# A state-space mixer turned to channels on the partitions, with the cross term as a third block of decayed scores

## The diff under test

From the mixing on, channels are on the partitions. `mix` uses xc (64 channels of one head) as the stationary operand and three decayed blocks as the moving one, the third for block 0 on block 1, and accumulates; `mix_off`, `exp_rc`, `scale_x` and `turn_y` go. z is computed with channels on the partitions. The sum of squares is squares on ACT, two additions on POOL and a product with a column of ones. The taps read the projection from PSUM instead of a padded copy. ACT loads two function tables a round where it loaded four (L514, L537, L577, L581). All step lists are new. Cut to its core:

```diff
 # TensorE
+            def in_z(b):
+                    pe.wait_ge(s_xt, b.ago(1).count(1, 1))
+                for m in range(MI):
+                    for k in range(KD):
+                        last = split3(pe, ps_z[:, m, :], pair(w_hi, w_lo, slice(None), k, ...), pair(xT_hi, xT_lo, ...), ...)
             def cumulate(b):
-                pe.matmul(ps_cum, l_dt[:, b.par, :, :].rearrange("p r n -> p (r n)"), upto, start=True, stop=True
+                pe.matmul(ps_cum, l_dt[:, :, :].rearrange("p r n -> p (r n)"), both_ways, start=True, stop=True
...
             def mix(b):
+                pe.wait_ge(s_mt, b.count(NB, NB))
...
+                for m in range(MI):
+                    for c in range(NT):
+                        for a in range(2):
+                            h = 2 * m + a
+                            last = pe.matmul(ps_y[HD * a:HD * a + HD, m, P * c:L], x_t[:, c, HD * h:HD * h + HD],
+                                             mt[:, h, 2 * P * c:2 * P + P * c], start=(c == 0), stop=(c == NT - 1))
+            def squares_sum(b):
+                pe.wait_ge(s_add, b.count(2, 2))
+                for c in range(NT):
+                    last = pe.matmul(ps_ss[:, c:c + 1], s_all[:, P * c:P * c + P], one_col[:, :], start=True, stop=True)
-                (in_x, 0), (cumulate, 1), (turn_y, 2), (turn_x, 1), (in_bc, 0), (scores, 1), (decay(0), 1),
-                (out, 2), (decay(1), 1), (in_z, 0), (step_size, 0), (mix, 1), (mix_off, 1)])
+                (in_x(0), 0), (scores, 1), (decay(0), 1), (in_x(1), 0), (decay(1), 1), (in_bc, 0), (step_size, 0),
+                (decay(2), 1), (out(0), 2), (turn_x, 1), (out(1), 2), (squares_sum, 2), (in_z, 0), (cumulate, 0),
+                (mix, 1)], spare=2)
 # ScalarE
-                act.activation(xc_pad[:, :, D_CONV - 1:], ps_xc, ACT.Copy).then_inc(s_pad, 1)
+            def normalise(b):
+                for c in range(NT):
+                    act.activation(x1_t[:, b.par, c, :], res[:, c, :], ACT.Identity,
+                                   bias=nm[:, c:c + 1], scale=rstd[:, c:c + 1]).then_inc(s_x1, 1)
             def squares(b):
+                act.activation(sq[:, :, :], y[:, b.par, :, :], ACT.Square).then_inc(s_sq, 1)
             def silu_z(b):
+                act.preload_act_table_set(SILU_SET)
             def silu_conv(b):
+                act.preload_act_table_set(LOG_EXP_SET)
-                (keys_high, 2), (cum_high, 1), (x_high_next, 0), (y_high, 2), (take_xc, 0), (take_bc, 0), (exp_rc, 1),
-                (exp_decay(0), 1), (take_x, 1), (squares, 2), (exp_decay(1), 1), (silu_z, 0), (silu_conv, 0),
-                (softplus, 0)], spare=2)
+                (exp_decay(0), 1), (y_high, 2), (exp_decay(1), 1), (conv_first, 0), (exp_decay(2), 1), (softplus, 0),
+                (normalise, 3), (squares, 2), (take_bc, 0), (take_x, 1), (x_high_next, 0), (take_sums, 2),
+                (keys_high, 1), (silu_z, 0), (cum_high, 0), (silu_conv, 0)], spare=2)
 # VectorE
-                            dve.scalar_tensor_tensor(out=conv[:, m, :], in0=xc_pad[:, m, k:k + L],
+                        dve.scalar_tensor_tensor(out=conv[:, m, by:L], in0=ps_xc[:, m, 0:L - by],
-                                             in1=g_m[:, 2 * c, :].unsqueeze(1).to_broadcast([P, H, P]),
+                                             in1=ps_g[:, j, :].unsqueeze(1).to_broadcast([P, H, P]),
+            def join(b):
+                    dve.tensor_tensor(ps_y[at], ps_y[at], xd[at], ALU.add).then_inc(s_t1, 1)
+                    dve.tensor_tensor(y[:, b.par, at], ps_y[:, at], zs[:, b.par, at], ALU.mult).then_inc(s_y, 1)
-                (keys_low, 2), (cum_parts, 1), (y_low, 2), (mask_g, 1), (normalise, 3), (taps(0, 1), 0), (weigh(0), 1),
-                (taps(1, 2), 0), (weigh(1), 1), (taps(2, 3), 0), (bias_dt, 0), (add_d, 1), (prep_once, 0),
-                (residual, 2), (log_decay, 0)], spare=2)
+                (join, 2), (residual, 3), (mask_g, 1), (weigh(0), 1), (negate, 3), (weigh(1), 1), (taps(0), 0),
+                (weigh(2), 1), (bias_dt, 0), (taps(1), 0), (log_decay, 0), (taps(2), 0), (cum_parts, 0), (prep_once, 0),
+                (keys_low, 2)], spare=2)
 # GpSimd
+            def add_squares(b):
+                pool.tensor_tensor(s_pair[:, :, :], sq[:, 0:2, :], sq[:, 2:4, :], ALU.add).then_inc(s_add, 1)
+                pool.tensor_tensor(s_all[:, :], s_pair[:, 0, :], s_pair[:, 1, :], ALU.add).then_inc(s_add, 1)
-                (x_low_next, 0), (spread_cum, 1), (inv_rms, 2), (scale_x, 1), (join, 1), (inv_std, 2)], spare=2)
+                (skip, 1), (y_low, 2), (inv_std, 3), (add_squares, 2), (x_low_next, 0), (inv_rms, 2), (spread_cum, 0)],
+                spare=2)
```

More of the change, by code:

```diff
@@ L127, in mixer_phase @@
     MI = DI // P
+    NB = 3
+    ROWS = 4 * NT * H
     C_Z, C_X, C_BC, C_DT = 0, DI, 2 * DI, 2 * DI + 2 * N_STATE
@@ L236, in mixer_phase @@
         s_x1_out = following.s_x1_out
[L238 to L250, removed]
+        s_xc, s_z, s_bc, s_small, s_g, s_E, s_T, s_out, s_Y, s_ss, s_cum = (
+            sem(n) for n in ("xc", "z", "bc", "small", "g", "E", "T", "out", "Y", "ss", "cum"))
+        s_tap, s_sq, s_yhi, s_zs, s_bcc, s_exp, s_xt, s_sx, s_dex, s_dln, s_xhi, s_chi, s_ms, s_x1 = (
+            sem(n) for n in ("tap", "sq", "yhi", "zs", "bcc", "exp", "xt", "sx", "dex", "dln", "xhi", "chi", "ms", "x1"))
+        s_conv, s_v, s_na, s_gm, s_mt, s_sp, s_l, s_res, s_st, s_mv, s_nm, s_t1, s_y, s_sel, s_wn, s_to_s = (
+            sem(n) for n in ("conv", "v", "na", "gm", "mt", "sp", "l", "res", "st", "mv", "nm", "t1", "y", "sel", "wn",
+                             "to_s"))
+        s_xlo, s_xd, s_lm, s_ylo, s_add, s_ri, s_ve, s_rs = (
+            sem(n) for n in ("xlo", "xd", "lm", "ylo", "add", "ri", "ve", "rs"))
         N_LOADS = 9
-        W_PARTS = (slice(C_X, C_X + DI), slice(C_Z, C_Z + DI), slice(C_BC, C_DT))
+        W_PARTS = (slice(C_X, C_X + DI), slice(C_BC, C_DT), slice(C_Z, C_Z + DI))
         block = ctx.enter_context(nc.Block())
@@ L320, in pair @@
                 return hi[at], lo[at]
[L322 to L337, removed]
@@ L339, in in_z, with in_x, run @@
-            def in_z(b):
+            def in_x(half):
+                def run(b):
+                    if half == 0:
+                        if b.before(1):
+                            pe.wait_ge(s_wprep, 1)
+                        pe.wait_ge(s_xhi, b.count(1, 1))
+                        pe.wait_ge(s_xlo, b.count(1, 1))
+                    if not b.before(1):
+                        pe.wait_ge(s_conv, b.ago(1).count(12, 10 + 2 * half))
+                    for m in (2 * half, 2 * half + 1):
+                        for k in range(KD):
+                            last = split3(pe, ps_xc[:, m, :],
+                                          pair(w_hi, w_lo, slice(None), k, slice(C_X + P * m, C_X + P * m + P)),
+                                          pair(xT_hi, xT_lo, slice(None), b.par, k), k == 0, k == KD - 1)
+                    last.then_inc(s_xc, 1)
+                return run
@@ L341, in in_z, with in_bc @@
+            def in_bc(b):
                 if b.before(1):
                     pe.wait_ge(s_wprep, 2)
[L343 to L359, removed]
+                if not b.before(2):
+                    pe.wait_ge(s_y, b.ago(2).count(2, 1))
                 for k in range(KD):
@@ L365, in step_size @@
             def step_size(b):
-                if not b.before(1):
-                    pe.wait_ge(s_rc, b.ago(1).count(1, 1))
+                if not b.before(2):
+                    pe.wait_ge(s_y, b.ago(2).count(2, 2))
                 for c in range(NT):
@@ L373, in step_size, with cumulate @@
                 last.then_inc(s_small, 1)
+            def in_z(b):
+                if b.before(1):
+                    pe.wait_ge(s_wprep, 3)
+                if not b.before(1):
+                    pe.wait_ge(s_xt, b.ago(1).count(1, 1))
+                for m in range(MI):
+                    for k in range(KD):
+                        last = split3(pe, ps_z[:, m, :],
+                                      pair(w_hi, w_lo, slice(None), k, slice(C_Z + P * m, C_Z + P * m + P)),
+                                      pair(xT_hi, xT_lo, slice(None), b.par, k), k == 0, k == KD - 1)
+                last.then_inc(s_z, 1)
+            def cumulate(b):
+                if b.before(1):
+                    pe.wait_ge(s_load, 16 * N_LOADS)
+                pe.wait_ge(s_l, b.count(1, 1))
+                if not b.before(1):
+                    pe.wait_ge(s_mt, b.ago(1).count(NB, NB))
+                if not b.before(2):
+                    pe.wait_ge(s_ms, b.ago(2).count(1, 1))
+                pe.matmul(ps_cum, l_dt[:, :, :].rearrange("p r n -> p (r n)"), both_ways, start=True, stop=True
+                          ).then_inc(s_cum, 1)
             def scores(b):
@@ L381, in scores, with decay @@
```

(250 more changed lines are left out.)

218 lines of the change are left out of this document (82 added, 136 removed).

## What the kernel has to compute

```python
z, xc, Bm, C, dtm = split(x @ in_proj_w.T, [512, 512, 8, 64, 8])   # widths
dt = softplus(Bm + dt_bias)
xc = silu(causal_conv4(xc, conv_w, conv_b))          # 4 taps, per channel
a  = exp(-exp(A_log) * dt)                           # per token and head
h_t = a_t * h_(t-1) + B_t * xc_t                     # B is C's slice, C is the last 64 columns as laid out
y   = h_t . C_t + xc * D_param
y   = rms_norm(y * silu(z), norm_w) @ out_proj_w.T
x1  = layernorm(x + y)
```

## Where the time went without the edit

| what | value |
|---|---|
| median of three runs (range) | 2327.06 us (2324.75 to 2331.25) |
| span of the profiled execution | 2326.5 us (its own time is among the three runs) |
| busy over the span: PE, DVE, ACT, POOL | 92%, 74%, 62%, 49% |
| mixer | about the first 750 us, 32 rounds |
| one round (second `decay` to second `decay`) | 400.23 to 423.39 us: 23.2 us |
| TensorE in that round: in_x, 24 matmuls of 256 columns (first 12 of them are one half) | 408.81 to 411.65, pitch 0.118 us |
| in_z, 12 matmuls of 512 columns | 400.69 to 403.48 |
| scores on B and C; one `decay` | 415.80 to 416.64; 423.39 to 423.86 |
| out, 24 matmuls of 256 columns | 418.95 to 423.39, pitch 0.118 us, in its middle 0.213 us |
| four conv_first-like activations (L494) on ACT | 1.93 us together |
| `bias_dt` (two), exp and ln of softplus | 0.16, 0.17, 0.21, 0.22 us |

### One profiled run, no edit

One profiled execution on the slowest core, in us unless ns is written; L12 is line 12 of the kernel. 1 busy time (PEld: TensorE's weight loads), 2 busy tenths in 40 slices (PEclk: granted clock), 3 DMA queues, 4 the chain that ended last, 5 costly groups with the idle time before them and its releaser, 6 DMA issues. The chain is left out here.

```text
span 2326.5 us, 53128 instructions
## 1 busy us (share of the span) xinstructions
PE 2146.5 (92%) x15740; PEld 1915.3 (82%) x15741; DVE 1713.8 (74%) x4450; ACT 1443.8 (62%) x3032; POOL 1150.5 (49%) x1376
## 2 busy tenths in 40 slices
PE   6989999898987897999999999999995999999968
PEld 5878888787876786888888888888885999999934
DVE  6877777777876324677776777767765999999956
ACT  6777777777775433666666666666662555555525
POOL 2556565555655001234343443433433777777767
PEclk9999999999998899999999999999997999999955
DMA  5443443434340353232222222222215877777558
GB/s 191 173 160 129 145 147 131 158 116 160 114 159 23 140 201 119 70 99 75 72 76 70 82 69 73 75 71 82 68 46 182 263 254 255 261 264 253 199 170 287
DMA packets 178776, 330.44 MB, mean 142 GB/s; under 512 B 26300, under 2 KB 52932, under 8 KB 178692
## 3 DMA queue, kind: packets, MB, share of 16 engines
q1 hardware_dynamic: 165732, 293.75, 38.2%
q0 software_dynamic: 12960, 35.67, 4.1%
HBM read 176.20 MB, written 153.15 MB: 142 GB/s over the span
## 5 line engine op out<-in xcount | busy, mean ns | idle before, releaser
L1604 ACT ACTIVATE b_wk_f<-b_ps_s,b_nmx 128x77 f32<-128x77 f32 x1024 | 233.6, 347 | 16.9 <-DVE b_nmx L1650 16.9
L620 DVE SCALAR_TENSOR_TENSOR a_conv<-a_xc_pad,a_cw,a_conv 128x256 f32<-128x256 f32 x384 | 219.5, 633 | 1.1 <-ACT a_conv L494 1.1
L1612 ACT ACTIVATE b_pT<-b_ps_pT 77x1024 f32<-77x1024 f32 x128 | 130.7, 1021 | 141.2 <-PE b_ps_pT L1510 141.1
L2071 ACT ACTIVATE c_hid<-c_ps_h,c_b_c 128x256 f32<-128x256 f32 x284 | 111.3, 475 | 161.2 <-PE c_ps_h L114 159.2
L2200 POOL DMA_INDIRECT made_scratch<-c_o_s,c_to x142 | 162.1, 1142 | 88.2 <-issue 45.7
L1875 POOL DMA_INDIRECT sent_scratch<-b_x_t,b_pos x128 | 128.5, 1004 | 141.9 <-DVE b_x_t L1746 102.0
L1666 DVE TENSOR_TENSOR k_wk_lo<-b_ps_oT,k_wk_lo 128x512 fp32r<-128x512 f32 x128 | 88.0, 688 | 130.4 <-ACT k_wk_lo L1618 105.1
L1595 ACT ACTIVATE b_qT<-b_ps_q,b_bq_s 128x256 f32<-128x256 f32 x256 | 107.5, 472 | 105.5 <-PE b_ps_q L114 104.3
L1891 POOL CAST w<-k_c_f 128x256 f32 (+1 forms) x32 | 15.0, 469 | 318.4 <-DMA k_c_f<-in_c_w 318.4
L112 PE MATMUL c_ps_o<-w,c_h_hi 128*128 x568 | 162.3, 286 | 5.5 <-DVE c_h_lo L2105 5.4
L113 PE MATMUL c_ps_o<-w,c_h_hi 128*128 x568 | 161.3, 284 | 0.0
(11 more groups left out here) (314 smaller groups left out, 7772.0 us busy)
## 6 DMA issues: line engine op xcount, KB each, us to landing
sent_scratch<-r_none SPq DMA_DIRECT2D x90, 780.0 KB, 6.1
b_wq_hi<-parts_scratch SPq DMA_DIRECT2D x18, 1024.0 KB
b_wq_lo<-parts_scratch SPq DMA_DIRECT2D x18, 1024.0 KB
k_wk_hi<-parts_scratch SPq DMA_DIRECT2D x18, 1024.0 KB
k_wk_lo<-parts_scratch SPq DMA_DIRECT2D x17, 1024.0 KB
d_got<-made_scratch SPq DMA_DIRECT2D x32, 512.0 KB, 4.9
keys_scratch<-k_k_s SPq DMA_DIRECT2D x8, 1232.0 KB, 4.7
b_kz<-keys_scratch SPq DMA_DIRECT2D x64, 154.0 KB, 2.8
```

Source lines behind the costliest of these rows:

```text
L620: dve.scalar_tensor_tensor(out=conv[:, m, :], in0=xc_pad[:, m, k:k + L], scalar=cw[:, m, k:k + 1], in1=conv[:, m, :], op0=ALU.mult, op1=AL ...
L1604: last = act.activation(pe_[:, u.par, c, :], s_scores[:, c // (C // GM), c % (C // GM), :], ACT.Exp, bias=nmx[:, u.par, c:c + 1])
L1612: act.activation(pT[:, u.par, :, :], ps_pT[0:LK, :, :], ACT.Copy).then_inc(s_pTc, 1)
L2071: last = act.activation(hid[:, t.par, T * m:T * m + T], ps_h[t.par][:, m // 2, T * (m % 2):T * (m % 2) + T], ACT.Gelu, bias=b1_c[:, head.p ...
```

## Measured

The kernel now needs 5.2% more time.

| | before | after |
|---|---|---|
| median | 2329.15 us (4 runs) | 2448.75 us (4 runs, 2447.86 to 2456.96) |
| ratio to before, 95% interval | | 1.0524 (1.0506 to 1.0541) |
| span of the profiled execution | 2326.5 us | 2447.3 us |
| busy PE, DVE, ACT, POOL over the span | 92, 74, 62, 49% | 87, 68, 57, 45% |
| one round of the mixer | 23.2 us | 27.2 us (decay(2) at 400.85 and 428.07) |

The account below looks back on a forecast made before the run. One loop through the mixer's new step lists was to set the round: its terms sum to 21.7 us, plus 0.7 for TensorE's clock, 22.4 us, 0.8 less than before; 26 us over 32 rounds gives 2300 us (2245 to 2350).

Parts of the forecast that it names:

- the clock's price: In the mixer, TensorE idles over 3 us ahead of the sum of squares; its clock may then drop, costing 0.7 us.
- one loop through the new lists: In the mixer, one dependency loop through the new step lists across the engines sets the round, at 21.7 us.
- The loop's length: Mixer steps from the end of one mix through the next mix sum to 21.7 us, before 0.7 for the clock.
- the leg of 2.2 us: In the mixer's loop: third weighing about 1.3 us, then bias and softplus 0.9, as bias_dt stands behind that weighing.
- The forecast's case for a slower kernel: Wait for the sum of squares leaves in_z at 0.213 us a matmul: 2.3 us lost, kernel 2353 us; slower, chance 0.26.
- The gain: A mixer round falls from 23.2 to 22.4 us, 0.8 less; over 32 rounds 26 us.
- The operations' prices: Costs in the mixer's loop: exponentials 1.0 us each, four first taps 1.9, squares 1.0, two POOL additions 2.0.
- the first leg: From the end of mix: half in_x, scores, decay, half in_x, decay on TensorE, 4.6 us, join alongside.
- cumulate with the mix: At the end of the mixer's loop: cumulate 0.4 us, then mix 3.4 us for 32 passes.
- two table loads fewer: On ACT in the mixer: frees 2.6 us, a third exponential takes back 1.0, but ACT isn't the bound.

## Review

### Why the prediction was wrong

The kernel was forecast at 2300 us (2245 to 2350) and took 2448.75, 5.2% more than before. The main cause: in the new step lists softplus stands ahead of squares on ScalarE and waits there for VectorE, so TensorE waits 5.9 us a round for the sum of squares, and after that wait its clock is low (granted 0.51 of full speed over the 6.2 us behind it). With softplus alone moved behind the eviction of the turned xc, the kernel took 2252 us, 0.968 of before; a round lost 6.8 us in the mean, 4.4 of them from the wait and 2.4 from the sum of squares and in_z behind it. The forecast had softplus on this path too, but put the way to it too short and the clock's price too low.

- That one loop through the new lists sets the round, and not any engine's work, was forecast and held: TensorE was busy for 150 of 200 us, after 182 before, and moving one step in a list gave 196 us. The rest of the change is no loss: with that step moved it is 3.2% faster than the kernel before.
- The loop's length was forecast at 21.7 us, with 0.7 more for the clock, and is 27.2. Leg by leg, from one round of the changed kernel's timeline:

| leg of the loop | forecast us | measured us |
|---|---|---|
| end of mix to the second exponential's start | 4.6 | 5.2 |
| second exponential, four first taps, third exponential | 3.9 | 3.75 |
| third weighing, bias, softplus | 2.2 | 4.7 |
| normalise, squares | 1.9 | 1.9 |
| two additions on POOL | 2.0 | 2.15 |
| sum of squares | 0.4 | 0.9 |
| in_z | 2.9 | 5.4 |
| cumulate, mix | 3.8 | 3.2 |

- The first wrong step is the leg of 2.2 us, which assumed that VectorE does the third weighing as soon as the third exponential ends. VectorE was late by 2.7 us: it had waited 1.73 us ahead of the second weighing for negate, whose input POOL makes only behind y's low part, and then had the second weighing and the first taps to do. No term of the forecast stood for this wait. With negate alone moved behind bias_dt the third weighing came 0.5 us behind the third exponential, this leg took 2.5 us in a round of its trace, and the kernel took 2377 us, 72 less.
- The second is the clock's price, put at 0.7 us a round. It was 2.5 us in in_z and 0.5 in the sum of squares. With TensorE's wait filled by 36 products that nothing reads, in_z took 3.0 us, the sum of squares 0.5 and the kernel 2379 us. The forecast's case for a slower kernel named this mechanism at 2.3 us a round and 2353 us; that size was right for in_z, though its total lacked the late VectorE. The error was to count it as the less likely case when the same forecast already had TensorE idle for over 3 us. Part of the price goes with a wait longer than that: with negate moved TensorE waited 3.6 us in the mean, and in_z took 4.3 to 4.6 us in 21 of 27 rounds, still 1.2 us or more above its fast time.
- The gain was reckoned against one round of 23.2 us, which is among the longer ones of the kernel before: its rounds run from 21.5 to 23.7 us, 22.7 in the mean. A round of 22.4 us would have gained 0.3 us and not 0.8, about 10 us in all where the forecast had 26.
- The operations' prices were sound. Exponentials, taps, squares and additions came within 0.15 us a leg. Two errors cancelled, by luck: the first leg took 0.6 us more than forecast, and cumulate with the mix, whose two channel halves overlap, 0.6 us less.
- That two table loads fewer would not matter because ScalarE isn't the bound fits what was measured: its busy time fell from 17.4 to 15.1 us a round, and the kernel was slower. No run put the loads back.

The Trainium skill, "TensorE: Matmul & The Clock Gate", Part 1, has the array's clock at 1.2 or 2.4 GHz, the lower one after idling. This case's traces agree: 0.213 us a matmul behind the wait of 5.9 us, about 0.12 with the wait filled.

### What to carry to other kernels

Where engines run fixed step lists, price a new order as a loop and put every step into it that stands ahead of the next link in that engine's list, with what that step waits for: a 0.2 us operation (softplus, negate) held up 1 us ones. A step whose input is late and whose result is wanted late, as softplus here, belongs behind those whose input is ready. And when the sum shows TensorE idle for several microseconds, take the slow clock behind the wait as the expected case.

### What the runs showed of the hardware

- Taps that read PSUM and SBUF took 0.47 us each (0.46 to 0.48), where those with two SBUF inputs took 0.48 in the median but up to 1.27, and so 0.63 on average. The step lists around them changed as well as their inputs, and no run isolates the reason.
- With 64-channel halves alternating, the 16 products of the new mix took 3.0 us. Each shows as two passes, so these are 16 passes of 256 columns and 16 of 128, about 0.09 us a pass or 0.5 ns a column; the old cross product, two passes of 512 columns on a stationary operand 128 columns wide, had taken about 1.0 us, 1.0 ns a column.
- A small VectorE operation of 32 x 128 took 1.91 us, ending with a GpSimd product that had begun a little earlier:

```profile
420.48 2.04 POOL L824 TENSOR_TENSOR a_to_t<-a_cum,a_to_t_sel 32x1024 fp32r<-32x1024 f32 x1 [6.23 <-DVE a_cum L672]
```

```profile
420.69 1.91 DVE L681 TENSOR_SCALAR a_to_s<-a_cum,a_to_s_sel 32x128 fp32r<-32x128 f32 x1
```

  It ends at 422.60, the other at 422.52, and it holds back join by about 1 us. An operation of the same kind on 64 x 128 in the same kernel's setup, with GpSimd idle, took 0.22 us. The Trainium skill, "SBUF — State Buffer", section "SBUF: two separate sides", has VectorE operations in a two-port mode or with two SBUF inputs share a pair of SBUF ports with GpSimd, which one instruction holds until it ends. The two ends agree with that, though no run here took the GpSimd operation away.
